# A graph network on one core: the spilled rows are gathered in batches of eight instead of one per unit of work

## Chip, cores and metric

One Trainium2 chip, one core of it. The metric is device time in microseconds (us) of one execution of the whole kernel; lower is better.

## What is computed

The graph has 12,500 nodes with 32 features each and 200,000 edges, sorted by the node that they point to. After a layer norm and a relu come twelve layers, all over the same edges:

```python
for W, b in lift:                       # 8 layers
    g = l2_normalize(segment_sum(h[src] * edge_weight[:, None], dst))
    h = l2_normalize(concat([h, g], axis=1) @ W + b)
for W, b in proj:                       # 4 layers
    g = segment_sum(h[src] * edge_weight[:, None], dst)
    h = tanh(concat([h, g], axis=1) @ W + b)
x = x + h
```

Then come a second layer norm and relu and one convolution, in which each edge has a radial network (64 hidden units) and products with spherical harmonics, its messages again added up by target node, and the sum with `x`.

## The kernel before

**Stages.** The kernel first sorts the edges into fixed slots (about 0 to 2.9 ms of the span), turns the sort into 0/1 matrices ("marks") that it stores in memory (to 3.4 ms), runs the twelve layers (3.4 to 8.7 ms, about 440 us each), and then the convolution (to the end).

**A layer.** Nearly all edges of a layer are handled in 100 units, five chunks of 20. For each unit the queue of SyncE loads two blocks of marks of 320 KB (L653). TensorE picks the source rows out of the feature matrix, which stays on chip, with 60 small matmuls (L1926), ScalarE copies them (L1621), TensorE turns them with 5 transposes (L1941), VectorE multiplies by the edge weights and splits the product into three bf16 parts (L1137, L1143, L1147, two halves each), and TensorE adds them up by target node with 20 matmuls (L1958). The last of these raises the semaphore `unit_added`. Software pipelining puts the 60 matmuls of unit n+1 ahead of the 20 of unit n-1. At the end of a chunk VectorE joins the sums (L1154) and TensorE clears them (L1949). On TensorE the units of a layer are written out one after the other; only the layer is a loop. VectorE, ScalarE and SyncE loop over chunks.

**The spilled edges.** Edges that found no slot are in up to 72 columns of 128. Their source rows are fetched from the copy of the features in memory (`table`) with one indirect DMA for each column (L768), on the GpSimd queue, in `gather_spilled`. The results, `spill_rows`, are used only after the 100 units: VectorE weighs them in nine batches of eight columns (`weigh_spilled`, L1178 to L1191) and TensorE adds them (L2003). GpSimd sends column t once t units of the layer are done: it waits for `unit_added`, then for its own earlier claim, then does a claim (L713, an addition of one element per partition that raises `spill_paced`), then issues the DMA. There is one turn of 72 columns in each layer of the profiled execution. The sort (L722, eight in a row) and the convolution (L786, twenty in a row) also issue indirect DMAs from GpSimd; the change does not touch them.

**Constants.** `SPILL_TURN, SPILL_BATCH = 72, 8`, `SPILL_BATCHES = 9`, `RING = 5` (slots for loaded marks, also the number that `unit_added` starts from), `UNITS = 100`.

Of the kernel before, what the change touches and what calls it, by code (L numbers as in the profile page):

```python
# [24 lines left out]
def build_gnn(nc, x, src, dst, edge_attr, edge_weight, lift_W, lift_b, proj_W, proj_b, w1, b1, w2, b2, out):  # L25
# [34 lines left out]
    UNITS = CHUNKS * STEPS  # L60
# [5 lines left out]
    SPILL_TURN, SPILL_BATCH, SPILL_RING = 72, 8, 2  # L66
    SPILL_BATCHES = SPILL_TURN // SPILL_BATCH
# [28 lines left out]
    RING = 5  # L96
# [2 lines left out]
    PICK_COLS = COLS_OF * CAP  # L99
    HALF_TILES = UNIT_TILES // 2  # L100
    MARKED_BY_ACT = 8
    SUMS_PER_BANK = 5
    SUM_BANKS = UNIT_TILES // SUMS_PER_BANK
    PARTS = 3
# [13 lines left out]
    assert QUARTERS * 4 == BLOCKS_PADDED and OUTS == 7  # L118
    LIFTS, PROJS = lift_W.shape[0], proj_W.shape[0]
    LAYERS = LIFTS + PROJS  # L120
    assert RING + SPILL_TURN < UNITS
    HIDDEN, RADIAL = w2.shape
    assert 2 * HIDDEN == LANES
    U = 8
# [46 lines left out]
    with ctx:  # L171
        def sb(name, shape, dt=F32):
            return ctx.enter_context(nc.sbuf_tensor(name, shape, dt))

        def sem(name):
            return ctx.enter_context(nc.semaphore(name))
# [59 lines left out]
        half_offsets = sb("half_offsets", [1, LANES * HALF_COLS], I32)  # L236
        unit_lanes = sb("unit_lanes", [LANES, 2, UNIT_TILES - MARKED_BY_ACT])
        trash_row = sb("trash_row", [LANES, LIST_COLS])[:, :]
# [98 lines left out]
        slot_row = carve(SLOT_TILES).bitcast(I32)  # L337
        lane_gap = message_words[:, 0:MARKED_BY_ACT * LANES // 2].bitcast(BF16).rearrange("p (t n) -> p t n", n=LANES)

# [80 lines left out]
        spill_dist_psum = psum[0:SPILL_PART, 7 * BANK + 256:7 * BANK + 256 + LANES]  # L420
        assert PICK_COLS * 3 <= BANK and SUMS_PER_BANK * PARTS * D <= BANK and SUM_BLOCKS * D <= BANK

# [71 lines left out]
        unit_added = sem("unit_added")  # L494
# [4 lines left out]
        spill_paced = sem("spill_paced")  # L499
# [191 lines left out]
        def _(pool):  # L691
# [20 lines left out]
            def claim(k, signal):  # L712
                g.tensor_tensor(claim_out[:, k:k + 1], claim_in[:, :], claim_in[:, :], ALU.add).then_inc(signal, 1)  # L713
# [41 lines left out]
            def gather_spilled(turn, i, stored, units):  # L755
                pool.wait_ge(table_stored, stored)
                pool.wait_ge(spill_used, turn * SPILL_BATCHES + SPILL_RING)
                claim(5, spill_load_claimed)
                g.dma_start(spill_rec, spill_records[:, bass.ds(i * SPILL_TURN, SPILL_TURN), :]).then_inc(spill_loaded, 16)
                pool.wait_ge(spill_load_claimed, turn + 1)  # L760
                for k in range(SPILL_BATCHES):
                    if k == 0:
                        pool.wait_ge(spill_loaded, 16 * turn + 16)
                    for t in range(k * SPILL_BATCH, (k + 1) * SPILL_BATCH):
                        pool.wait_ge(unit_added, units + RING + t)
                        pool.wait_ge(spill_paced, turn * SPILL_TURN + t + 1)
                        claim(6, spill_paced)
                        g.indirect_dma_start(out=spill_rows[:, t, :], out_offset=None, in_=table,  # L768
                                             in_offset=bass.IndirectOffsetOnAxis(
                                                 ap=spill_rec[:, t, 0:1].bitcast(I32), axis=0)  # L770
                                             ).then_inc(spill_gathered[k // 3], 16)

            with pool.Fori(0, LAYERS, 1) as layer:
                turns = pool.value_load(spill_turns[0:1, 0:1], min_val=1, max_val=MAX_SPILL_TURNS)
                base = pool.value_load(spill_bases[0:1, bass.ds(layer, 1)], min_val=0, max_val=LAYERS * MAX_SPILL_TURNS)
                with pool.Fori(0, turns, 1) as i:
                    gather_spilled(base + i, i, 16 * layer + 16, layer * UNITS)
# [34 lines left out]
        def _(dve):  # L812
# [273 lines left out]
            def make_marks(slot, at):  # L1086
                own = UNIT_TILES - MARKED_BY_ACT
                v.tensor_copy(unit_lanes[:, slot, :], slot_lane[:, bass.ds(at * UNIT_TILES, own)]).then_inc(lanes_copied, 1)
                dve.wait_ge(lanes_copied, at + 1)
                v.memset(waited[:, 0:1], 0.0)  # L1090
                v.tensor_scalar(mark_ring[:, 2 + slot, 0, :], source_ring[:, slot, :], own_lane[:, 0:1], None, ALU.is_equal,
                                saturate=False)
                v.tensor_tensor(mark_ring[:, 2 + slot, 1, 0:own * LANES].rearrange("p (t n) -> p t n", n=LANES),
                                columns[:, :].rearrange("p (a n) -> p a n", a=1).to_broadcast([LANES, own, LANES]),
                                unit_lanes[:, slot, :].rearrange("p (t a) -> p t a", a=1).to_broadcast(
                                    [LANES, own, LANES]), ALU.is_equal, saturate=False).then_inc(marks_made, 1)
# [53 lines left out]
            def join_chunk(j):  # L1150
                to = hg[:, bass.ds(j * UNIT_TILES, UNIT_TILES), D:2 * D].rearrange(
                    "p (k t) d -> p k t d", t=SUMS_PER_BANK)
                for k in range(SUM_BANKS):
                    joined = v.tensor_reduce(  # L1154
                        to[:, k, :, :], unit_sums[:, k, 0:SUMS_PER_BANK * PARTS * D].rearrange(
                            "p (t c d) -> p t d c", c=PARTS, d=D), AX, ALU.add)
# [403 lines left out]
        def _(act):  # L1560
# [23 lines left out]
            def mark_some(slot, at):  # L1584
                own = UNIT_TILES - MARKED_BY_ACT
                if not (isinstance(at, int) and at == 0):
                    act.wait_ge(marks_made_act, at)
                for t in range(MARKED_BY_ACT):
                    ins = a.activation(lane_gap[:, t, :], columns[:, :], ACT.Abs,
                                       bias=slot_lane[:, bass.ds(at * UNIT_TILES + own + t, 1)], scale=-1.0)  # L1590
                ins.then_inc(gaps_made, 1)
                act.wait_ge(gaps_made, at + 1)
                a.activation(waited[:, 1:2], ones[:, 0:1], ACT.Copy)
                a.activation(mark_ring[:, 2 + slot, 1, own * LANES:UNIT_COLS].rearrange("p (t n) -> p t n", n=LANES),
                             lane_gap[:, :, :], ACT.Relu, bias=ones[:, 0:1], scale=-1.0, saturate=False
                             ).then_inc(marks_made_act, 1)
# [224 lines left out]
        def _(pe):  # L1821
# [124 lines left out]
            def clear_unit_sums(joined):  # L1946
                pe.wait_ge(chunk_joined, joined + 1)
                for k in range(SUM_BANKS):
                    mm(unit_sums[:, k, 0:SUMS_PER_BANK * PARTS * D], zeros_bf[:, 0:LANES],  # L1949
                       zeros_bf[:, 0:SUMS_PER_BANK * PARTS * D], start=True, stop=True)  # L1950

# [208 lines left out]
```

## Time and profile before

| | |
|---|---|
| time, median of 3 runs (lowest to highest) | 12188.07 us (12184.14 to 12190.21) |
| the profiled execution: its time / its span | 12190.21 us / 12188.6 us |
| busy share of the span: TensorE, VectorE, ScalarE, GpSimd | 63%, 77%, 26%, 42% |
| indirect DMAs of spilled rows (L768) | 864, 12 layers of 72 |
| claims of all stages (L713) | 1199 |

The time is that of the program on the device; the span runs from the first to the last instruction of the program. Busy shares are averages over stages that differ: in the layers TensorE is busy seven to eight tenths, in the convolution VectorE nine tenths. In the profile PE is the TensorE matmul, PEld its weight load, DVE VectorE, ACT ScalarE, POOL GpSimd, SP SyncE.

### The profile page before, as it was taken

What the parts mean: (1) busy time and instruction counts of PE and PEld (TensorE: products, weight loads), DVE (VectorE), ACT (ScalarE), POOL (GpSimd) and SP (SyncE); (2) the same over time, 40 slices, a digit from 0 to 9 for tenths busy, and PEclk for the clock granted to TensorE, in tenths of its full rate; (3) what the DMA queues carried; (4) which work ended last, traced back from release to release, by engine and by line L of the source; (5) the groups of instructions that cost most, each with busy time, mean ns of one, the idle gap of its engine ahead of it and who ended that gap; (6) DMA issues with size and microseconds to landing.
All of it is one profiled execution on the core that took longest, in us unless ns stands there. A gap on an engine that the chain in (4) does not pass through costs nothing.

```text
span 12188.6 us, 344970 instructions
## 1 busy us (share of the span) xinstructions
PE 7737.3 (63%) x130026; PEld 5100.9 (42%) x130039; DVE 9368.7 (77%) x19419; ACT 3132.9 (26%) x7975; POOL 5125.8 (42%) x5783
## 2 busy tenths in 40 slices
PE   2444444430067787787787788778677777777773
PEld 1333333320056666666666666666322222222221
DVE  7666666654777777777777777777899999999995
ACT  0000000003722222222222222222244444444431
POOL 2666666651021121121122122112487777777771
PEclk8555555555588998898898899889555555555555
DMA  4000000004764554464464465556121222122221
GB/s 159 21 21 21 21 21 21 21 25 159 280 195 145 170 167 148 148 191 144 146 198 140 146 186 164 161 152 196 35 37 34 36 35 37 34 36 35 36 33 17
DMA packets 717801, 1210.30 MB, mean 99 GB/s; under 512 B 176136, under 2 KB 338731, under 8 KB 713491
## 3 DMA queue, kind: packets, MB, share of 16 engines
q1 hardware_dynamic: 433940, 1057.96, 27.3%
q0 software_dynamic: 146832, 68.64, 5.3%
q10 hardware_dynamic: 136012, 67.95, 2.3%
q8 instruction: 907, 14.86, 0.5%
q14 instruction: 110, 0.90, 0.0%
HBM read 1051.25 MB, written 140.48 MB: 98 GB/s over the span
## 4 chain that ended last, share of the span: by engine, by line
PE 32%; DVE 21%; issue 19%; DMA 3%; POOL 2%; DVEq 1%; ACT 0%; SPq 0%; another core or an unknown queue 0%; POOLq 0%; ACTq 0%
PE psum L1926 12%; PE psum L1958 9%; PE psum L1941 5%; DVE space L1438 3%; DVE space L1472 2%; DMA space<-src_rows 2%; DVE space L1434 2%; PE psum L2033 2%; DVE space L1406 2%; PE psum L2003 2%; DVE space L1483 1%; DVE space L1416 1%; DVE space L1471 1%; DVE space L1476 1%; POOL space L786 1%
## 5 line engine op out<-in xcount | busy, mean ns | idle before, releaser
L786 POOL DMA_INDIRECT space<-feature_table,space x2000 | 2419.2, 1210 | 615.6 <-issue 615.3
L713 POOL TENSOR_TENSOR claim_out<-claim_in 128x1 f32<-128x1 f32 x1199 | 240.0, 200 | 5482.2 <-DMA table<-space 2500.3
L1926 PE MATMUL psum<-space 128*32 128x125 fp8e4 x72000 | 1645.4, 223 | 514.6 <-issue 469.8
L1137 DVE TENSOR_TENSOR space<-psum,space 128x320 f32<-128x320 f32 x2400 | 1067.0, 486 | 1050.4 <-PE psum L1941 1043.3
L2049 PE MATMUL psum<-w_mix,space 64*128 64x448 f32 x4144 | 1841.5, 986 | 0.0
L1621 ACT ACTIVATE space<-psum 128x375 f32<-128x375 f32 x2400 | 924.9, 435 | 3198.6 <-PE psum L1926 3134.6
L722 POOL DMA_INDIRECT slots<-space x1568 | 1506.8, 961 | 450.1 <-issue 426.1
L1926 PEld LDWEIGHTS psum<-space 128*32 128x32 bf16 x72000 | 1172.9, 96 | 977.0 <-issue 971.6
L1958 PE MATMUL psum<-space 128*128 128x96 bf16 x24000 | 1254.4, 205 | 64.5 <-issue 35.1
L1958 PEld LDWEIGHTS psum<-space 128*128 128x128 fp8e4 x24000 | 1083.2, 96 | 203.0 <-issue 75.0
L1866 PE MATMUL psum<-space 128*128 128x100 bf16 x1568 | 295.0, 278 | 1300.7 <-DVE space L956 1138.7
L1147 DVE TENSOR_TENSOR space<-space 128x320 f32<-128x320 f32 x2400 | 1064.3, 485 | 0.0
L1143 DVE TENSOR_TENSOR space<-space 128x320 f32<-128x320 f32 x2400 | 1061.0, 483 | 0.0
L768 POOL DMA_INDIRECT space<-table,space x864 | 835.3, 967 | 394.1 <-issue 392.6
L1941 PE MATMUL psum<-identity,space 128*128 128x128 f32 x6000 | 887.3, 279 | 43.6 <-ACT space L1621 34.5
L1571 ACT ACTIVATE space<-psum 100x400 bf16<-100x400 f32 x392 | 197.6, 504 | 2332.3 <-remote 1585.7
L1866 PEld LDWEIGHTS psum<-space 128*128 128x128 bf16 x1568 | 198.7, 135 | 1390.8 <-DVE space L956 1191.7
L1434 DVE TENSOR_TENSOR space<-psum,space 128x512 f32<-128x512 f32 x1036 | 706.1, 682 | 67.3 <-remote 29.6
L1698 ACT ACTIVATE space<-space,b_col,w_col 128x256 f32<-128x256 f32 x518 | 310.2, 600 | 1692.7 <-PE psum L2049 1432.6
L1714 ACT ACTIVATE space<-columns,space 128x128 bf16<-128x128 f32 x2072 | 655.3, 387 | 186.5 <-issue 176.5
L2046 PE MATMUL psum<-space,ones_bf 3*128 3x448 bf16 x2072 | 553.8, 532 | 229.5 <-DVE space L1438 131.6
L1941 PEld LDWEIGHTS psum<-identity,space 128*128 128x128 f32 x6000 | 642.7, 142 | 61.6 <-ACT space L1621 47.4
(278 smaller groups left out, 12142.4 us busy)
## 6 DMA issues: line engine op xcount, KB each, us to landing
space<-marks SPq DMA_DIRECT2D x2400, 320.0 KB
space<-src_rows SPq DMA_DIRECT2D x102, 640.0 KB, 4.8
marks<-space SPq DMA_DIRECT2D x100, 640.0 KB, 3.1
space<-distances ACTq DMA_DIRECT2D x200, 320.0 KB
space<-block_ids SPq DMA_DIRECT2D x198, 200.0 KB
slots<-space SPq DMA_DIRECT2D x82, 448.0 KB, 9.9
space<-feature_table,space POOLq DMA_INDIRECT x2072
slots<-space POOLq DMA_INDIRECT x1608, 2.1
```

The costliest lines, as they stand in the source:

```text
L722: g.indirect_dma_start(out=slots, out_offset=bass.IndirectOffsetOnAxis(ap=stage_row[:, s, c:c + 1], axis=0), in_=stage[:, s, c, :], in_off ...
L768: g.indirect_dma_start(out=spill_rows[:, t, :], out_offset=None, in_=table, in_offset=bass.IndirectOffsetOnAxis(ap=spill_rec[:, t, 0:1].bi ...
L786: g.indirect_dma_start(out=gathered_rows[0:SLOTS, half, t, :], out_offset=None, in_=feature_table, in_offset=bass.IndirectOffsetOnAxis(ap= ...
L1137: v.tensor_tensor(row[:, half, :], slots_of_unit[:, half, :], slot_w[:, bass.ds(at * UNIT_TILES + k * HALF_TILES, HALF_TILES)].rearrange(" ...
L1143: v.tensor_tensor(left[:, half, :], row[:, half, :], tops[0][:, half, :], ALU.subtract).then_inc(left_split, 1)
L1147: v.tensor_tensor(least[:, half, :], left[:, half, :], tops[1][:, half, :], ALU.subtract).then_inc(least_split, 1)
L1434: v.tensor_tensor(prod_s[:, at, :, :], radial[:, bank, 0:MIX_S].rearrange("p t (u j) -> p t u j", j=2 * U), z[:, :, 0:2, :].rearrange("p t ...
L1621: a.activation(to[:, s0:s1, :, :], pair_picked[:, bank, 0:(s1 - s0) * PICK_COLS].rearrange("p (k c r) -> p k c r", k=s1 - s0, r=CAP), ACT.Copy
L1926: last = mm(pair_picked[D * g:D * (g + 1), bank, (s - s0) * PICK_COLS:(s - s0 + 1) * PICK_COLS], parts[:, q * SRC_PER_TILE + s, c, :], cel ...
L1941: last = nc.tensor.transpose(slots_of_unit[:, c * LANE_GROUPS:(c + 1) * LANE_GROUPS, :].rearrange("p t d -> p (t d)"), picked[:, q % 2, c, ...
L1958: last = mm(unit_sums[:, t // SUMS_PER_BANK, to:to + PARTS * D], mark_ring[:, q % RING, 1, t * LANES:(t + 1) * LANES], message_halves[:, q ...
L2049: last = mm(radial[:, 2 * ring + odd, 0:MIX_S + MIX_V], hidden[odd * HIDDEN:(odd + 1) * HIDDEN, slot, upper * LANES:(upper + 1) * LANES], ...
```

## The change

The constant `SPILL_PACE = 8` is new, and `gather_spilled` waits and claims once for a batch of eight columns instead of once for each column. Batch k (k = 0 to 8) goes out when 8k units of the layer are done; its eight indirect DMAs follow each other with nothing between them. The assert is fitted to the new last wait.

```diff
+    SPILL_PACE = 8
...
-    assert RING + SPILL_TURN < UNITS
+    assert RING + SPILL_PACE * (SPILL_BATCHES - 1) < UNITS
...
                 for k in range(SPILL_BATCHES):
                     if k == 0:
                         pool.wait_ge(spill_loaded, 16 * turn + 16)
+                    pool.wait_ge(unit_added, units + RING + SPILL_PACE * k)
+                    pool.wait_ge(spill_paced, turn * SPILL_BATCHES + k + 1)
+                    claim(6, spill_paced)
                     for t in range(k * SPILL_BATCH, (k + 1) * SPILL_BATCH):
-                        pool.wait_ge(unit_added, units + RING + t)
-                        pool.wait_ge(spill_paced, turn * SPILL_TURN + t + 1)
-                        claim(6, spill_paced)
                         g.indirect_dma_start(out=spill_rows[:, t, :], out_offset=None, in_=table,
                                              in_offset=bass.IndirectOffsetOnAxis(
                                                  ap=spill_rec[:, t, 0:1].bitcast(I32), axis=0)
```

## Rows read from the trace of the kernel before

**Rows 1.** The page's DMA queues: that of instruction fetches (packets, MB, share).
```profile
q8 instruction: 907, 14.86, 0.5%
```

**Rows 2.** The page, costliest groups: busy, mean ns | idle before, releaser.
```profile
L713 POOL TENSOR_TENSOR claim_out<-claim_in 128x1 f32<-128x1 f32 x1199 | 240.0, 200 | 5482.2 <-DMA table<-space 2500.3
...
L768 POOL DMA_INDIRECT space<-table,space x864 | 835.3, 967 | 394.1 <-issue 392.6
```

**Rows 3.** Waits, 3947 to 4085 us, units with gathers: us, times, longest.
```profile
POOL claim_out L713 <- PE psum L1958: 78.1, 38, 6.9
...
PE psum L1926 <- issue: 18.5, 39, 0.5
```

**Rows 4.** Half the units of the second layer: L1137, first and last start.
```profile
L1137 DVE TENSOR_TENSOR space<-psum,space x26: 480/486/492, 3962.3 to 4004.5; 128x320 f32<-128x320 f32 x26
...
L1137 DVE TENSOR_TENSOR space<-psum,space x12: 480/486/492, 4130.9 to 4145.5; 128x320 f32<-128x320 f32 x12
...
L1137 DVE TENSOR_TENSOR space<-psum,space x55: 480/481/492, 4127.9 to 4210.5; 128x320 f32<-128x320 f32 x55
```

**Rows 5.** Timeline of PE around the layer's last gather: start, us, what.
```profile
4127.03 1.16 PE L1926 MATMUL psum<-space 128*32 128x125 fp8e4 x46
4128.69 0.42 PE L1926 MATMUL psum<-space 128*32 128x125 fp8e4 x14 [0.50 <-issue]
...
4130.58 1.04 PE L1926 MATMUL psum<-space 128*32 128x125 fp8e4 x60
...
4133.08 1.04 PE L1926 MATMUL psum<-space 128*32 128x125 fp8e4 x60
...
4140.87 0.90 PE L1958 MATMUL psum<-space 128*128 128x96 bf16 x17 [1.52 <-issue]
```

**Rows 6.** Timeline of POOL: two gathers in a row, and the last one.
```profile
4082.62 0.96 POOL L768 DMA_INDIRECT space<-table,space  x1 [0.45 <-issue]
...
4083.96 0.96 POOL L768 DMA_INDIRECT space<-table,space  x1 [0.15 <-issue]
...
4127.34 0.96 POOL L768 DMA_INDIRECT space<-table,space  x1 [0.45 <-issue]
```

**Rows 7.** Timeline of PE and PEld around those two gathers in a row.
```profile
4083.32 0.88 PE L1926 MATMUL psum<-space 128*32 128x125 fp8e4 x34
...
4083.93 0.13 PEld L1926 LDWEIGHTS psum<-space 128*32 128x32 bf16 x2 [0.15 <-issue]
...
4084.70 0.13 PEld L1926 LDWEIGHTS psum<-space 128*32 128x32 bf16 x3 [0.64 <-issue]
...
4085.45 0.56 PE L1926 MATMUL psum<-space 128*32 128x125 fp8e4 x24 [0.49 <-issue]
...
4087.82 1.76 PE L1926 MATMUL psum<-space 128*32 128x125 fp8e4 x60
```

**Rows 8.** Stretches: length, busy of PE, PEld, DVE, ACT, POOL, PEclk, DMA share, GB/s.
```profile
4082.00:4086.00 4.00, 2.99 (x84) 2.23 (x81) 2.35 (x6) 0.26 (x1) 2.29 (x4) 1.00 0.87 275
4086.00:4090.00 4.00, 3.45 (x68) 2.67 (x68) 4.00 (x10) 1.36 (x4) 0.00 (x0) 0.57 0.52 136
```

**Rows 9.** Timeline of POOL: first and last of eight in the sort.
```profile
1500.01 0.98 POOL L722 DMA_INDIRECT slots<-space  x1 [0.15 <-issue]
...
1508.88 0.96 POOL L722 DMA_INDIRECT slots<-space  x1 [0.31 <-issue]
```

**Rows 10.** Timelines of POOL and PE in the convolution, twenty gathers in a row.
```profile
10023.11 1.19 POOL L786 DMA_INDIRECT space<-feature_table,space  x1 [0.18 <-issue]
10024.60 1.20 POOL L786 DMA_INDIRECT space<-feature_table,space  x1 [0.31 <-issue]
...
10024.27 0.80 PE L2069 MATMUL psum<-space 128*128 128x32 bf16 x24 [3.78 <-DVE space L1490]
```

**Rows 11.** All gathers of the second layer, and the first use of their rows.
```profile
L768 POOL DMA_INDIRECT space<-table,space x72: 958/962/1310, 3871.2 to 4127.3; - x72
...
4217.55 0.69 DVE L1178 TENSOR_TENSOR space<-space 128x512 f32<-128x512 f32 x1 [0.23 <-DVE space L1169]
```

## The prediction, made before the changed kernel was run

> **What bounds the kernel now.** I read the page first, then the waits and timelines of one stage. The change touches only the twelve layers, some 440 us each. There the groups on the page [rows 2] show what the change can save on GpSimd: 864 gathers and 864 of the 1199 claims, in front of which the engine sat idle. GpSimd bounds nothing in a layer. The waits of a stretch with gathers [rows 3] show the direction: the claim waits for the matmul that ends a unit (L1958), and nobody waits for GpSimd by any semaphore. The rows are first used at 4217.55 us, 90 us after the last gather was issued [rows 11]. So by the waits alone, when they are fetched is of no account.
>
> The same rows hold a hint against that: 39 times in these 138 us, about once a unit, TensorE stopped for up to 0.5 us at L1926 and waited for "issue", that is for nothing the profile shows. So I compared units with a gather to units without. In each layer columns 0 to 71 go out with the first 72 units, and the last 28 units have none; the work is the same. VectorE does each unit at L1137 in two halves, the second 0.4 us after the first [rows 4]. So 26 halves from 3962.3 to 4004.5 are 13 units, (42.2 - 0.4) / 12 = 3.48 us apart. The 12 halves right after the last gather are six units, (14.6 - 0.4) / 5 = 2.84 us apart. All 27 steps without gathers, one chunk border among them, take 82.6 us, 3.06 each. The 71 steps with gathers and three borders take 4127.3 - 3871.2 = 256.1 us, 3.61 each [rows 11]; 72 such steps are 260 us.
>
> The timeline of TensorE shows how [rows 5, 6]. The gather starts at 4127.34. TensorE gets through 46 of the 60 matmuls, stops, and goes on at 4128.69, 1.35 us after the gather's start; the weight loads of this stretch show the same stop with a few instructions in its middle. The next unit, with no gather, does its 60 matmuls in 1.04 us without a stop, and the one after that starts 4133.08 - 4130.58 = 2.50 us later. **A gather from GpSimd costs TensorE 3.48 - 2.50 = 0.98 us**, though they share no data. TensorE's instructions in a layer are written out, 170 for the 85 matmuls of a unit with their weight loads, and are fetched as they are needed: 907 packets carry 14.86 MB [rows 1], and waits of the same kind without any gather (1.52 us at 4140.87 [rows 5]) look like fetches that came late. My reading: while GpSimd works on an indirect DMA, TensorE gets hardly any new instructions, and lives on what it has queued.
>
> The Trainium skill ("SBUF — State Buffer", section "SBUF: two separate sides") says of the engine side that only VectorE and GpSimd contend, and that TensorE never waits on anyone. By that rule the gathers would cost TensorE nothing and the change would leave the time at 12,188; the trace does not agree, with 3.48 us against 2.50 us a unit.
>
> **The change part by part.** *Claims and waits removed.* 756 claims of 0.2 us [rows 2] and as many waits go. GpSimd is idle over half of each unit (0.96 + 0.19 of 3.48 busy), so this is worth nothing; uncovered it would be 151 us, but nobody waits for it. The idle time moves to the end of each batch. *Queue.* Behind the waiting instruction on GpSimd there are only more gathers and the next layer's record load, which waits for the layer's end anyhow. SyncE's queue isn't passed by anything. The last batch goes out at unit 64 instead of the last column at unit 71, so the first use has even more slack. The bytes are the same.
>
> *Eight gathers in a row.* The layers before have no eight in a row. The sort has [rows 9]: 8.87 us for 7 steps, 1.27 apart. The price for TensorE must be bounded. From below: the following ones cost nothing because TensorE is stopped once and then served between them. From above: TensorE stands for the whole batch. The nearest rows are 39 pairs in this stage, 1.34 to 2.4 us apart, that the waits at chunk borders push together. In one of them [rows 6, 7], gathers at 4082.62 and 4083.96, TensorE ran 32 weight loads from its queue, then did 2 at 4083.93, 3 at 4084.70, and went on freely at 4085.45, 1.49 us after the start of the second. So between two close gathers it gets about five matmuls, 0.09 us of work. I take this upper end: each following gather costs 1.27 - 0.09 = 1.18 us, a batch 0.98 + 7 x 1.18 = 9.2 us, where eight single ones cost 7.8.
>
> *The pace between batches.* Now comes the larger loss. Units with single gathers have no other waits: 3.48 is 2.50 + 0.98. Units without gathers don't run at 2.50 but at 2.84 just after one and at 3.06 over the whole stretch, because of the late fetches. At present the single gathers hide this; between batches it will show.
>
> *The clock.* After the pair above the granted clock fell from 1.00 to a mean of 0.57 over 4 us, and L1926 took 1.76 us instead of 1.04 [rows 7, 8]. A stop of nine us will do it too. At the lower level TensorE runs at 1.04 / 1.76 = 0.59 of its pace. 0.57 over 4 us is 3.4 us at half, so 3.4 x 0.41 = 1.4 us for each batch; that is the lower end, since the stop here is longer.
>
> *Sum for a layer.* Without any gathers the first 72 units would take 72 x 3.06 = 220 us. Units soon after a stop do better, 2.84; half of the 0.22 I put down to the chunk border in the other figure (an estimate from these two rows), so 72 x 0.11 = 8 us come off: 212. Nine batches add 9 x (9.2 + 1.4) = 95.4; one of them, that at unit 40, falls into the wait at a chunk border and hides about 3. New: 304.4. Now: 72 x 3.61 = 260. Difference +44.5 us a layer, +534 in twelve. The profiled execution took 12190.21 (its span 12188.6 and 1.6 around it), 2 us above the median of the runs shown, so **12,190 + 534 = 12,724; I say 12,725 us.**
>
> **Rivals.** (1) *Amortised, faster.* The batch stops TensorE once and lets instructions through between gathers. With 212 us for the units, the batches may add up to 260 - 212 = 48 us, 5.3 a batch, before the change turns slower: the deciding point is (5.3 - 0.98) / 7 = 0.62 us for each following gather. At nothing for them: 212 + 9 x 0.98 = 221, 12 x 39 = 468 us faster, 11,720; at half of 0.62 about 11,960. For it speaks the convolution: there GpSimd gathers twenty in a row 1.5 us apart, and TensorE did 24 matmuls in 0.80 us at 10024.27, with the gathers of 10023.11 and 10024.60 on either side [rows 10]. So a gather does not stop TensorE everywhere; the convolution is a loop, where the instructions may be at hand. Against it: the pair in the layers.
> (2) *Linear, slower by less.* Each gather costs 0.98 wherever it is, and the clock holds: 212 + 71 - 3 = 280, +20 x 12 = +240, 12,430. If the late fetches also vanish in the rest that a batch gives (2.50 a unit for 63 units, 21 us less): 259, the time of now, which makes part of the next case.
> (3) *No change.* By the waits alone, or if gains and losses cancel: 12,188.
>
> **How the numbers follow.** I give my forecast 0.60, the linear rival 0.20, the amortised one 0.13, no change 0.07. A difference under 0.2% (24 us) is about what can't be told from none. So faster 0.13, same 0.07, slower 0.80. The likeliest case itself spans 12,450 to 13,000: below, the batch at 9.2 without the clock and with units of 2.70; above, gathers 1.49 apart as in the convolution (+0.22 x 7 x 108 = +166) and 1 us more of half clock for each batch (+108). The range must hold 8 in 10, so it takes in the linear rival and some of no change: 12,200 to 13,000.
>
> **What would show it.** In the profile after: L768 still 864, L713 443; gathers 1.27 us apart in eights. In each batch TensorE should be nearly empty for nine us, L1926 broken into handfuls with "issue" before them, and the waits PE L1926 <- issue should grow several times. PEclk should dip after each batch, and the layers' slices show it. Units between batches should lie 2.5 to 2.9 us apart with single waits of 1 to 2 us. The convolution and the sort should be unchanged to a few us. The forecast is wrong if TensorE does whole units within a batch, which would be rival 1, or if the clock stays at 1.00.

## The result, and the profile after

The changed kernel takes **12,914.63 us** (median of four runs, 12,894.70 to 12,926.64) where the kernel before takes 12,189.14 (12,184.14 to 12,197.38, four runs beside it): a ratio of **1.0597, interval 1.0580 to 1.0613**, or 725 us slower. The forecast was 12,725, with 12,200 to 13,000 as the range. The profiled execution after has a span of 12,881.8 us, a little under the others.

The page after: costliest groups (busy, mean ns | idle before, releaser) and granted clock in 40 slices. All lines of the kernel are one further on than before, so L1926 is now L1927, L1958 is L1959, L1137 is L1138:
```profile
PEclk9999999995678787787787787787755565555555
L714 POOL TENSOR_TENSOR claim_out<-claim_in 128x1 f32<-128x1 f32 x443 | 94.8, 214 | 6431.4 <-DMA table<-space 2772.0
L1138 DVE TENSOR_TENSOR space<-psum,space 128x320 f32<-128x320 f32 x2400 | 1065.8, 485 | 1769.1 <-PE psum L1942 1740.1
L1959 PE MATMUL psum<-space 128*128 128x96 bf16 x24000 | 1472.1, 214 | 472.3 <-issue 410.8
L1927 PE MATMUL psum<-space 128*32 128x125 fp8e4 x72000 | 1483.7, 230 | 310.0 <-issue 304.1
L769 POOL DMA_INDIRECT space<-table,space x864 | 845.3, 978 | 268.8 <-issue 266.0
```
The reader is to see that the gathers are the same 864 and cost GpSimd 10 us more [rows 2], that 756 claims are gone as meant, that the clock reads 7 and 8 in the layers' slices instead of 8 and 9, and that the loss is elsewhere: VectorE at L1138 now waits 1740 us for TensorE's results. Before, the clock and the same group read as follows on the page:
```profile
PEclk8555555555588998898898899889555555555555
L1137 DVE TENSOR_TENSOR space<-psum,space 128x320 f32<-128x320 f32 x2400 | 1067.0, 486 | 1050.4 <-PE psum L1941 1043.3
```
The twelve layers last from the first start of this line to its last. Before, by that line's own instructions (count: duration min/median/max, first and last start):
```profile
L1137 DVE TENSOR_TENSOR space<-psum,space x2400: 473/482/493, 3430.3 to 8547.3; 128x320 f32<-128x320 f32 x185
```
And after, the same view for all layers, then for the first 72 units of the second layer and for its last 28:
```profile
L1138 DVE TENSOR_TENSOR space<-psum,space x2400: 475/481/493, 3390.8 to 9237.9; 128x320 f32<-128x320 f32 x185
...
L1138 DVE TENSOR_TENSOR space<-psum,space x145: 477/481/493, 3880.5 to 4196.2; 128x320 f32<-128x320 f32 x145
...
L1138 DVE TENSOR_TENSOR space<-psum,space x55: 477/481/493, 4196.2 to 4278.7; 128x320 f32<-128x320 f32 x55
```
The stage of the layers went from 5117.0 to 5847.1 us: **+730, all of the loss.** The last 28 units take 82.5 us, as before [rows 4]; the first 72 take 315.7 us where they took 258.3. What comes behind the layers is as it was (3641 us before, 3644 after). What lies ahead of them was 40 us shorter in this execution; its length varied from 3362 to 3430 us over the fourteen profiles of this study, though no edit touches it.

A batch in the trace after, GpSimd's timeline, first two gathers and last (start, us, what [idle before]):
```profile
4416.01 0.97 POOL L769 DMA_INDIRECT space<-table,space  x1
4417.29 0.95 POOL L769 DMA_INDIRECT space<-table,space  x1 [0.30 <-issue]
...
4424.80 0.94 POOL L769 DMA_INDIRECT space<-table,space  x1 [0.31 <-issue]
```
and TensorE's through the same time:
```profile
4416.20 0.80 PE L1927 MATMUL psum<-space 128*32 128x125 fp8e4 x42
4417.31 0.29 PE L1927 MATMUL psum<-space 128*32 128x125 fp8e4 x4 [0.30 <-issue]
...
4420.29 0.39 PE L1927 MATMUL psum<-space 128*32 128x125 fp8e4 x5 [0.50 <-issue]
...
4426.74 0.48 PE L1959 MATMUL psum<-space 128*128 128x96 bf16 x4 [1.70 <-issue]
4427.47 0.66 PE L1959 MATMUL psum<-space 128*128 128x96 bf16 x6 [0.25 <-issue]
...
4429.33 1.49 PE L1927 MATMUL psum<-space 128*32 128x125 fp8e4 x60
```
TensorE spends its queue (42 matmuls), and then for ten us gets a handful of one to five matmuls at a time, mostly 0.75 us apart, each with "issue" ahead of it: 32 in all, about four for each gather. The rows left out are of the same kind. It runs freely again from 4427.47, 11.5 us after the batch began. The granted clock through the same batch (stretches; columns as in [rows 8]):
```profile
4420.00:4426.00 6.00, 2.05 (x16) 1.13 (x17) 0.00 (x0) 0.49 (x1) 4.52 (x5) 0.51 0.14 14
4426.00:4433.00 7.00, 6.00 (x152) 5.03 (x155) 2.87 (x7) 1.16 (x3) 0.00 (x0) 0.69 0.40 105
```
and through the first 72 units of the second layer:
```profile
3880.50:4196.20 315.70, 227.94 (x6142) 185.08 (x6135) 185.85 (x445) 57.48 (x144) 73.08 (x81) 0.83 0.54 152
```
A mean of 0.51 over 6 us is 5.9 us at the half level (1.2 GHz), 0.69 over 7 us is 4.3 more: 10.2 us at half for this batch, of which under 4 fall behind the stop, into work (L1927 took 1.49 us at 4429.33 instead of 1.04). In the 72 units 0.17 x 2 x 315.7 = 107 us at half, 11.9 a batch.

### The profile page after: what moved, and what is told of

The parts are those of the page before. It is cut to its first block, busy times and chain, and to the rows that moved or that the text cites. A ratio compares the mean times of both kernels' runs of the same rounds, so it can differ in the third digit from the quotient of the medians.

```text
span 12881.8 us, 342702 instructions
## 1 busy us (share of the span) xinstructions
PE 7922.8 (62%) x130026; PEld 5298.1 (41%) x130039; DVE 9363.2 (73%) x19419; ACT 3162.7 (25%) x7975; POOL 4996.6 (39%) x5027
## 3 DMA queue, kind: packets, MB, share of 16 engines
q0 software_dynamic: 146832, 68.64, 5.9%
q8 instruction: 907, 14.86, 0.5%
## 4 chain that ended last, share of the span: by engine, by line
PE 29%; DVE 21%; issue 16%; another core or an unknown queue 7%; DMA 3%; POOL 2%; DVEq 1%; ACT 1%; SPq 0%; POOLq 0%; ACTq 0%
PE psum L1927 10%; PE psum L1959 8%; PE psum L1942 6%; DVE space L1439 3%; DVE space L1472 2%; DVE space L1473 2%; PE psum L2034 2%; DMA space<-src_rows 2%; DVE space L1435 2%; DVE space L1407 1%; PE psum L2004 1%; DVE space L1417 1%; DVE space L1484 1%; DVE space L1477 1%
## 5 line engine op out<-in xcount | busy, mean ns | idle before, releaser
L714 POOL TENSOR_TENSOR claim_out<-claim_in 128x1 f32<-128x1 f32 x443 | 94.8, 214 | 6431.4 <-DMA table<-space 2772.0
L1138 DVE TENSOR_TENSOR space<-psum,space 128x320 f32<-128x320 f32 x2400 | 1065.8, 485 | 1769.1 <-PE psum L1942 1740.1
L1622 ACT ACTIVATE space<-psum 128x375 f32<-128x375 f32 x2400 | 952.4, 435 | 3886.4 <-PE psum L1927 2877.6
L1959 PE MATMUL psum<-space 128*128 128x96 bf16 x24000 | 1472.1, 214 | 472.3 <-issue 410.8
L1927 PE MATMUL psum<-space 128*32 128x125 fp8e4 x72000 | 1483.7, 230 | 310.0 <-issue 304.1
L1959 PEld LDWEIGHTS psum<-space 128*128 128x128 fp8e4 x24000 | 1199.3, 101 | 716.8 <-issue 608.4
L1927 PEld LDWEIGHTS psum<-space 128*32 128x32 bf16 x72000 | 1165.2, 101 | 619.7 <-issue 613.1
L1942 PE MATMUL psum<-identity,space 128*128 128x128 f32 x6000 | 964.7, 296 | 359.5 <-ACT space L1622 346.6
L1942 PEld LDWEIGHTS psum<-identity,space 128*128 128x128 f32 x6000 | 700.3, 151 | 407.1 <-ACT space L1622 387.5
```

What stands on the lines that cost most here:

```text
L1138: v.tensor_tensor(row[:, half, :], slots_of_unit[:, half, :], slot_w[:, bass.ds(at * UNIT_TILES + k * HALF_TILES, HALF_TILES)].rearrange(" ...
L1622: a.activation(to[:, s0:s1, :, :], pair_picked[:, bank, 0:(s1 - s0) * PICK_COLS].rearrange("p (k c r) -> p k c r", k=s1 - s0, r=CAP), ACT.Copy
L1927: last = mm(pair_picked[D * g:D * (g + 1), bank, (s - s0) * PICK_COLS:(s - s0 + 1) * PICK_COLS], parts[:, q * SRC_PER_TILE + s, c, :], cel ...
L1942: last = nc.tensor.transpose(slots_of_unit[:, c * LANE_GROUPS:(c + 1) * LANE_GROUPS, :].rearrange("p t d -> p (t d)"), picked[:, q % 2, c, ...
L1959: last = mm(unit_sums[:, t // SUMS_PER_BANK, to:to + PARTS * D], mark_ring[:, q % RING, 1, t * LANES:(t + 1) * LANES], message_halves[:, q ...
```

## The experiments

"First 72 units" below is the time from the first to the 73rd start of VectorE's unit work, a mean over the twelve layers, which I took from each trace; "pairs", "fours" and "eights" are how many gathers go out together. In the two kernels with 72 gathers over 96 units, only 54 and 52 of them fall into the first 72 units.

| kernel | us (runs) | to before | first 72 units |
|---|---|---|---|
| before, beside these runs | 12,137 to 12,144 | | 256.3 (profile of before) |
| no gathers (memset in their place) | 11,693.71 (1) | -450 | 217.7 |
| no gathers, five claims a unit | 11,681.98 (1) | -456 | 216.6 |
| plain DMAs from GpSimd, eights | 11,706.06 (1) | -438 | 217.1 |
| plain DMAs from SyncE, eights | 11,833.39 (1) | -311 | 229.2 |
| pairs | 12,480.41 (1) | +336 | 284.1 |
| fours | 12,840.69 (1) | +698 | 312.7 |
| eights (the change) | 12,914.63 (4) | +725 | 315.3 |
| eights, a claim ahead of each | 12,696.33 (1) | +554 | 299.6 |
| eights, five claims ahead of each | 11,871.19 (1) | -266 | 234.2 |
| singles, half the rows each | 12,141.35 (1) | -1 | 254.7 |
| singles, spread over 96 units | 12,042.11 (6) | -101 | 240.2 |
| singles over 96 units, threes at the borders | 12,166.48 (12) | +29 | 244.5 |
| plain DMAs in the convolution | 12,121.56 (1) | -16 | 254.0 |

The change was timed against 12,189 on another chip; differences in the table are to the runs beside each kernel. The last kernel has the layers of before, and there its first 72 units take 254.0 us and not 256.3; so two us of a difference to 256.3 may be the chip's.

### Are the gathers the cause at all? (no gathers)

```diff
-    g.indirect_dma_start(out=spill_rows[:, t, :], ..., in_=table, in_offset=...)
+    g.memset(spill_rows[:, t, :], 1.0)
```
with the waits and the claim once in eight units, as the change has them.

> Leaves the gathers of the spilled rows in the twelve layers out: GpSimd fills the rows with a constant instead (0.1 us each), so the spilled edges add wrong values; all else as before. Theory (a gather from GpSimd stops TensorE's supply of instructions): the first 72 units of a layer run like the quiet last 28, 3.06 us each, 220 us instead of 257, so about 37 x 12 = 440 us less than before: 11,750. Rival (gathers cost nothing by themselves, and only the batching hurts by its waits): the time of before, 12,190.

Measured: 11,693.71 us. The gathers before cost the kernel 450 us though nothing waits for GpSimd by any semaphore. TensorE's waits in the layers (us, times, longest), and its timeline where it waits without any gather:
```profile
PE psum L1924 <- issue: 162.1, 188, 2.2
...
PE psum L1956 <- issue: 120.7, 141, 2.2
```
```profile
4004.27 0.56 PE L1956 MATMUL psum<-space 128*128 128x96 bf16 x9 [0.95 <-issue]
...
4022.72 0.90 PE L1956 MATMUL psum<-space 128*128 128x96 bf16 x17 [1.57 <-issue]
```
What is left are the late fetches, 329 waits in the stage's 4661 us; between the two shown there is one more, at 4013.52, so here they come 9.2 us apart. The queue of fetches moves 14.86 MB in 907 packets, 16.4 KB each. The Trainium skill ("Advanced Engine Details and Errata", section "ISA Cache") speaks of cache lines of 16 KB or 256 instructions, of two such lines, and of 128 KB on TensorE. The trace agrees on the line: 907 packets have that size, and at 170 instructions in 2.50 us a line lasts 3.8 us by this estimate; of the 328 distances between these waits 68 are of 4 to 6 us and 148 of 8 to 10 us, near one and two lines with a wait. How many lines TensorE holds no run shows.

### Which part of a gather does it? (plain DMAs on GpSimd, on SyncE)

```diff
-    g.indirect_dma_start(out=spill_rows[:, t, :], ..., in_=table, in_offset=...)
+    g.dma_start(spill_rows[:, t, :], table[t * LANES:(t + 1) * LANES, :])
```

> As the changed kernel, batches of eight every eight units, but each column is a plain DMA of 128 neighbouring rows from the GpSimd queue, not an indirect one, so the rows are the wrong ones; the bytes are the same. Theory A (what stops TensorE is GpSimd writing the DMA's descriptors, indirect or not): each takes 0.6 us instead of 0.95, about 0.9 apart, a batch is 7 us of stop plus 2.7 for the clock, 212 + 9 x 9.2 = 295 us for 72 units against 257: 12,190 + 38 x 12 = 12,640. Theory B (only an indirect DMA does it): like a layer without gathers, 11,750.

> The same plain DMAs of 16 KB in eights every eight units, but from SyncE's queue, behind its loads of marks; SyncE's loop over chunks is written out. Rows are the wrong ones, bytes the same. Theory (GpSimd stops TensorE, not the traffic): no stops inside a batch, the granted clock stays at 1.00, 11,750 plus what the eight issues hold up the marks (under 3 us a batch, 300 us in all). Rival (the traffic of the gathered rows stops TensorE): stops and half clock as in the changed kernel, 12,900.

Measured: 11,706.06 and 11,833.39 us. The group of GpSimd's plain DMAs in the first:
```profile
L769 POOL DMA_DIRECT2D space<-table x864 | 458.8, 539 | 29.5 <-issue 25.5
```
They are just as many, write as many rows, and come in eights closer together than the gathers; GpSimd's DMA queue moves the same 146,832 packets and 68.64 MB. Yet the first 72 units take 217.1 us, as with none. So neither GpSimd's writing of a DMA nor the traffic stops TensorE: **only a DMA with indices does.** The second kernel, with the loop over chunks written out for SyncE, is slower than the first; the difference lies in the first 72 units (229.2 us a layer against 217.1), and its cause is open. It is still 311 us under before.

### Is it GpSimd being busy? (no gathers, five claims a unit)

```diff
+    for r in range(5):
+        pool.wait_ge(spill_paced, (turn * SPILL_TURN + t) * 5 + r + 1)
+        claim(6, spill_paced)
+    g.memset(spill_rows[:, t, :], 1.0)
```

> Leaves the gathers out like no_gathers, but GpSimd does five claims for every unit (1.5 us of small additions and waits) in their place, still one wait for unit_added each. Theory (only the indirect DMA stops TensorE): as without gathers, about 450 us under before, 11,700. Rival (any work of GpSimd does it): 12,150.

Measured: 11,681.98 us. GpSimd's groups, 4655 claims in place of 443:
```profile
L713 POOL TENSOR_TENSOR claim_out<-claim_in 128x1 f32<-128x1 f32 x4655 | 1044.5, 224 | 5316.7 <-DMA table<-space 2511.7 <-PE psum L1956 1299.5 <-DVE space L985 632.7
```
More work on GpSimd than the gathers were, and no cost: its ordinary instructions leave TensorE alone.

### Does a smaller gather stop TensorE for less? (singles, half the rows)

```diff
-    out=spill_rows[:, t, :],             ap=spill_rec[:, t, 0:1]
+    out=spill_rows[0:LANES // 2, t, :],  ap=spill_rec[0:LANES // 2, t, 0:1]
```

> As before, one gather a unit, but each fetches only 64 of the 128 rows (the other half of the spilled rows keeps what was there). Theory A (the stop lasts as long as GpSimd works through the indices): the indirect DMA takes 0.5 to 0.6 us instead of 0.96 and the stop falls to about half, 12,190 - 12 x 20 = about 11,950. Theory B (the stop is fixed for each indirect DMA): as before, 12,150 to 12,190.

Measured: 12,141.35 us, as before. The group of the gathers on the page:
```profile
L769 POOL DMA_INDIRECT space<-table,space x864 | 781.9, 905 | 390.6 <-issue 365.2
```
and the timeline of TensorE and GpSimd around one of them:
```profile
3905.52 0.90 POOL L769 DMA_INDIRECT space<-table,space  x1 [0.45 <-issue]
...
3906.82 0.37 PE L1927 MATMUL psum<-space 128*32 128x125 fp8e4 x11 [0.47 <-issue]
```
Half the rows take 0.905 us of GpSimd instead of 0.967, and TensorE goes on 1.30 us after the gather's start where it was 1.35 [rows 5]. The stop is nearly all fixed, one price per DMA.

### How does it grow with the batch? (pairs, fours)

```diff
+    if t % 2 == 0:
+        pool.wait_ge(unit_added, units + RING + t)
+        pool.wait_ge(spill_paced, turn * (SPILL_TURN // 2) + t // 2 + 1)
+        claim(6, spill_paced)
```
(with 4 for the fours).

> The change with batches of two every two units. Theory: the second of a pair costs 1.18 us where a single one costs 0.98, so 36 x 0.2 = 7 us a layer, +86 us in all, if the clock holds: 12,280; up to 12,500 if it falls at times. Rival (the loss comes from the lost claims or the order of the waits and not from the length of the stop): as much as with eight, 12,900. Rival (neighbouring gathers share a stop): under 12,100.

> The change with batches of four every four units. Eight cost +725 us against before, two +336. Theory (the supply stops for the whole batch, then the granted clock is low for a while): between the two, 12,600 to 12,800 where before takes about 12,150. Rival (each batch costs a fixed sum beside the gathers): then half as many batches as with two cost less, under 12,400.

Measured: 12,480.41 and 12,840.69 us. Nearly half of the loss is there with pairs (336 of 725) and nearly all with fours. The pairs are far above the 12,280 of a clock that holds, and just under the 12,500 put down for one that falls at times. In their timeline TensorE's block of 60 falls into four pieces instead of two, over 3.4 us:
```profile
3968.89 1.15 PE L1927 MATMUL psum<-space 128*32 128x125 fp8e4 x47
...
3971.98 0.29 PE L1927 MATMUL psum<-space 128*32 128x125 fp8e4 x5 [0.46 <-issue]
```
The stretch of the first 72 units:
```profile
3857.00:4140.00 283.00, 230.44 (x6133) 186.47 (x6136) 185.99 (x444) 55.99 (x144) 89.25 (x108) 0.93 0.57 169
```
A clock of 0.93, so 0.07 x 2 x 283 = 40 us at half a layer where before had about 10 (0.98 over 258). Pairs already bring the clock down. The fours came out above what I had put down (12,600 to 12,800): with the first gather of a batch at 0.98 us, each following one costs 1.43 us ((312.7 - 217.7) / 18 = 5.28 a batch), and 1.41 in the eights (97.6 / 9 = 10.84). The price of a following gather is the same in fours and eights. In the pairs the second costs 0.86 (66.4 / 36 = 1.84), and a single 0.54 in all (38.6 / 72), since the late fetches hide behind its stop.

### Do the missing claims matter? (eights, a claim ahead of each)

```diff
     for t in range(k * SPILL_BATCH, (k + 1) * SPILL_BATCH):
-        pool.wait_ge(unit_added, units + RING + t)
+        if t % SPILL_BATCH == 0:
+            pool.wait_ge(unit_added, units + RING + t)
         pool.wait_ge(spill_paced, turn * SPILL_TURN + t + 1)
         claim(6, spill_paced)
```

> The change with its batches of eight, but with the wait for its own claim and the claim kept ahead of each of the eight gathers, as before the change; only the waits for units are taken out. Theory (the claims are nothing to TensorE, only the gathers' spacing counts): as slow as the changed kernel or slightly slower, 12,850 to 13,050, since the gathers lie 1.6 us apart instead of 1.25 and the batch is longer. Rival (the dropped claims are what hurts): 12,190.

Measured: 12,696.33 us. This missed: I had expected gathers 1.6 us apart and a little more than the change's time, as the batch gets longer; it was some 170 us less. Timelines of GpSimd and of TensorE in a batch:
```profile
4420.11 0.96 POOL L769 DMA_INDIRECT space<-table,space  x1 [0.15 <-issue]
...
4421.45 0.96 POOL L769 DMA_INDIRECT space<-table,space  x1 [0.15 <-issue]
```
```profile
4420.04 0.29 PE L1959 MATMUL psum<-space 128*128 128x96 bf16 x3 [0.41 <-issue]
4420.77 0.56 PE L1959 MATMUL psum<-space 128*128 128x96 bf16 x5 [0.44 <-issue]
```
The gathers are 1.34 us apart instead of 1.25, and that gave 1.7 us a batch ((315.3 - 299.6) / 9). In the five rows from 4419.29 to 4422.23 a handful comes each 0.75 us, where the change's batch leaves some out (1.70 us ahead of 4426.74); but later in this batch TensorE waits 2.16 and 1.05 us too, so why 0.09 us do so much is open. The rival, that the lost claims and not the batch do the harm (12,190), fell too: with all claims back the loss is still 554 us.

### Eights with long gaps (five claims ahead of each)

```diff
+    for r in range(5):
+        pool.wait_ge(spill_paced, (turn * SPILL_TURN + t) * 5 + r + 1)
+        claim(6, spill_paced)
     g.indirect_dma_start(...)
```
with the wait for `unit_added` once in eight, and the gathers 2.9 us apart (median), so that a batch lasts 20 us, the work of eight units.

> The change with its batches of eight, but five claims ahead of each gather, so that the gathers of a batch lie about 2.6 us apart instead of 1.25. Theory (what makes the batch dear is that the stops join up, so TensorE stands for whole stretches and its clock falls): the stops come apart, the clock holds, and a batch costs 8 x 0.98 again; with the late fetches hidden in the batch the time is about that of before, 12,100 to 12,250. Rival (sending eight for one wait costs by itself, whatever the spacing): 12,700 or more, as with one claim ahead of each.

Measured: **11,871.19 us, 266 under before and under both kernels** (a single run; the stage of the layers took 4869 us against 5117). That was better than expected. TensorE's waits from 3778 to 3850 us, with 23 gathers, and this stretch by engine:
```profile
PE psum L1928 <- issue: 3.3, 10, 0.5
PE psum L1960 <- issue: 2.6, 4, 1.6
```
```profile
3778.00:3850.00 72.00, 63.71 (x1968) 52.81 (x1957) 59.16 (x143) 17.93 (x47) 53.84 (x141) 1.00 0.66 198
```
and the same two views of before, 4000 to 4072, with 20 gathers:
```profile
PE psum L1926 <- issue: 9.5, 20, 0.5
```
```profile
4000.00:4072.00 72.00, 60.10 (x1720) 47.98 (x1722) 52.08 (x124) 15.28 (x40) 23.74 (x41) 1.00 0.64 188
```
Before, each gather stops TensorE at L1926. Here 10 waits there and 4 at L1960, late fetches among them, stand against 23 gathers, and 1968 matmuls are done instead of 1720. The timeline shows both sorts (a gather that stops the block of 60, and one that doesn't):
```profile
3823.16 0.97 POOL L770 DMA_INDIRECT space<-table,space  x1 [0.27 <-issue]
3824.45 0.38 PE L1928 MATMUL psum<-space 128*32 128x125 fp8e4 x12 [0.47 <-issue]
...
3829.52 1.04 PE L1928 MATMUL psum<-space 128*32 128x125 fp8e4 x60
3830.75 1.23 POOL L770 DMA_INDIRECT space<-table,space  x1 [0.27 <-issue]
3832.02 1.04 PE L1928 MATMUL psum<-space 128*32 128x125 fp8e4 x60
```
The unit from 3829.52 to 3832.02 holds a gather and takes 2.50 us, as if there were none. I sorted the units with one gather by where it starts against the start of the block of 60. Starts of up to 1.2 us after it give medians of 3.4 to 3.5 us a unit (80 units, only six of them at 0.3 to 0.6 us), starts of 1.2 to 1.8 us 2.5 (some 180 units), and later ones, whose stop can reach into the next block, 2.9 to 3.0. Before, some 755 of the 864 gathers start at 0.3 to 0.6 us, since each waits for `unit_added`, and there the median is 3.49. A likely reason is that what TensorE has queued lasts longer there: 40 instructions of L1960 take 1.04 us, as 120 of L1928 do. This is argued from the traces; no kernel moved a single gather within its unit.

### Do single gathers hide the late fetches? (singles, spread; threes at the borders)

```diff
-    pool.wait_ge(unit_added, units + RING + t)
+    pool.wait_ge(unit_added, units + RING + 4 * t // 3)
```

> The opposite of the change: single gathers as before, but column t waits for unit 4t/3, so that every fourth unit has none and the last goes out at unit 94 of 100. Theory: a gather's stop of 0.98 us also hides TensorE's late fetches of instructions, which cost about 0.5 a unit only where no gather is near. So the units without a gather run at 2.50 to 2.6 instead of 3.0: 72 x 3.48 + 28 x 2.55 instead of 72 x 3.48 + 28 x 3.0, 12 us a layer with chunk borders counted, up to 150 us faster than before. Rival (late fetches cost the same wherever the quiet units are): no change.

Measured: 12,042.11 us, ratio 0.9915 (0.9898 to 0.9933), that is 8 us a layer where 12 were expected. (The second layers of the two profiles, 328.6 against 340.9 us, differ by 12, but that of before comes from another chip.) The same 72 gathers, three in four units: a unit with one takes 3.46 us (median), and in the stretch with gathers one without takes 2.50, with no late fetch. TensorE's waits in the second layer, first of this kernel:
```profile
PE psum L1926 <- issue: 33.1, 72, 0.5
```
The longest is 0.5 us: 72 gathers, 72 stops, and not one late fetch in 328 us. Then 57 gathers in singles and five threes, four of them at the chunk borders, where TensorE waits anyhow, and one at unit 95 (`UNIT_OF_COLUMN` is a list made for it):
```diff
-    pool.wait_ge(unit_added, units + RING + t)
+    pool.wait_ge(unit_added, units + RING + UNIT_OF_COLUMN[t])
```

> As spread34, with another choice of units: at each of the four inner chunk borders, where TensorE waits for the joined sums, three gathers go out together after unit 20, 40, 60 and 80 and none after the next; the other columns lie thinner over the rest (about two in three units), three at unit 95. Theory (a stop within a wait for VectorE is free): up to 70 us faster than spread34, 1.2 to 1.5% under before. Rival (three in a row bring the clock down after each border, four times a layer, 48 x 1.4 to 2.7 us): as fast as spread34 or 60 us slower, within 1% of before.

Measured: 12,166.48 us, ratio 1.0025 (1.0017 to 1.0034), 130 us worse than the spread singles, each against its own runs of before. Stretches of the first 72 units, of the spread kernel and of this one:
```profile
3843.00:4083.00 240.00, 207.86 (x6112) 169.47 (x6105) 185.51 (x444) 55.09 (x144) 65.56 (x108) 1.00 0.65 198
```
```profile
3809.00:4053.00 244.00, 208.97 (x6097) 171.37 (x6088) 184.53 (x441) 55.34 (x144) 62.30 (x102) 0.97 0.62 193
```
The clock is 0.97 instead of 1.00: three close gathers cost more than the border's wait hides, and pull the clock down as well. The first 72 units are 4.3 us slower, the last 28, with two of the threes, 6.8 (94.8 against 88.0).

### Do loops suffer? (plain DMAs in the convolution)

```diff
-    g.indirect_dma_start(out=gathered_rows[0:SLOTS, half, t, :], ..., in_=feature_table, in_offset=...)
+    g.dma_start(gathered_rows[0:SLOTS, half, t, :], feature_table[t * SLOTS:(t + 1) * SLOTS, :])
```

> The kernel before, with the 2000 indirect gathers of the convolution as plain DMAs of 125 neighbouring rows from GpSimd's queue, so the convolution sees the wrong rows. Theory (where TensorE loops over the same instructions, a gather does not stop it, and VectorE sets the pace): within 30 us of before. Rival (gathers stop TensorE there as well): over 100 us faster, and the waits of TensorE for issue fall.

Measured: 12,121.56 us, 16 us less. All 2000 gathers of that stage, back to back in twenties, cost at most that, where 864 in the layers cost 450. The time alone could mean that VectorE, nine tenths busy there, hides the stops. But TensorE's own waits in the profile of before, 8700 to 12,000 us, with 1975 gathers, are few:
```profile
PE psum L2069 <- issue: 23.5, 9, 4.7
...
PE psum L2046 <- issue: 2.7, 13, 0.6
```
That is 22 waits for "issue" and 26 us, and with plain DMAs in the same stretch it is 12 waits and 27.5 us. So in this stage the gathers hardly stop TensorE. That it is the loop which makes the difference fits both stages, but is argued: no kernel had the layers' units in a loop.

## Why the prediction was right, and where its steps missed

**The direction and the mechanism held.** The waits said that nobody waits for GpSimd, and by them 12,188 stood. The reading from 3.48 against 2.50 us a unit was right in kind: without gathers the kernel is 450 us faster. Its wording, "while GpSimd works on an indirect DMA", is what the runs bear out, and the word indirect does all the work: plain DMAs and claims cost nothing. The Trainium skill ("SBUF — State Buffer", section "SBUF: two separate sides") says of the engines' ports to that memory that TensorE never waits on anyone. The kernels with plain DMAs and claims agree (217.1 and 216.6 us for 72 units). Where the DMA has indices TensorE does wait (256.3), but for "issue", which the profile ties to no port; the prediction took a rule on ports for one on the whole engine.

**The sum.** Its terms for a layer, as forecast and as measured over the twelve: units without gathers 212 us, measured 217.7 (+5.7; the rebate of 8 us for the chunk border was too large); nine batches 92.4 net of the border, measured 315.3 - 217.7 = 97.6 (+5.2); the state before 260, measured 256.3 (+3.7: the second layer, on which it rested, is the slowest of the twelve with 258.3, and the 72nd step, put at the mean of 3.61, came to 2.2). The difference is thus 59.0 instead of 44.5, 174 us in twelve layers; some 22 more are between the end of a layer and the next. 534 + 174 + 22 = 730, the stage's loss. The 22 are hardly the change's: from the last unit of a layer to the next layer it is 97.6 us after and 95.3 in the profile of before, but 97.9 in the kernel with plain DMAs in the convolution, whose layers are those of before. No term was off by much, but all three erred to one side of a small difference between large ones.

**The batch.** 9.2 us of stop and 1.4 of clock were forecast, 10.6; 10.8 came. The gathers were 1.25 us apart (1.27 forecast). Five matmuls between two gathers came near the mean of four: the handfuls come 0.75 us apart, and some are left out. The clock term was called a lower end and was one: 10 to 14 us at half a batch instead of 3.4, though most of it lies in the stop itself, where it costs little. What falls behind the restart is some 3 to 7 us, an estimated 1.2 to 2.9 us of loss by the factor 0.41. That the batch still came to 10.8 has some luck in it: the shares of stop and clock in it were not measured apart.

**The signs to look for.** Right were the counts of L768 and L713, the handfuls with "issue", the dips in PEclk, and the convolution. Wrong was that the waits PE L1926 <- issue would grow several times: they fell from 469.8 us to 304.1, and L1958's rose from 35.1 to 410.8. A batch is longer than a unit, so the stop passes from one line to the next; both together went from 505 to 715 us. Part of the rest has another name. TensorE before L1942, as the page has it after:
```profile
L1942 PE MATMUL psum<-identity,space 128*128 128x128 f32 x6000 | 964.7, 296 | 359.5 <-ACT space L1622 346.6
```
Before, this was 34.5 us. ScalarE is not slow here; it waits itself. TensorE and ScalarE in the batch that begins at 4055.80:
```profile
4059.39 0.25 PE L1927 MATMUL psum<-space 128*32 128x125 fp8e4 x3 [0.49 <-issue]
...
4067.85 1.33 PE L1942 MATMUL psum<-identity,space 128*128 128x128 f32 x5 [8.21 <-ACT space L1622]
```
```profile
4061.62 0.49 ACT L1622 ACTIVATE space<-psum 128x375 f32<-128x375 f32 x1 [9.13 <-remote]
4067.41 0.39 ACT L1622 ACTIVATE space<-psum 128x250 f32<-128x250 f32 x1 [5.30 <-remote]
```
All 60 matmuls of the unit are on record by 4059.64, and at the start of a chunk no matmul of L1959 lies between. Yet ScalarE's two copies, which wait only for L1927's signals, start at 4061.62 and 4067.41 ("remote" stands where the profile can't name who ended a wait). By the semaphore's own records the second signal came at 4067.39, 7.75 us after the end of the matmul that gives it. Before, 822 of the 2400 signals of L1926 came 0.3 to 1.6 us late in this sense; without gathers, with claims alone and with plain DMAs none was over 0.04 us late. So a gather delays what TensorE signals too, or TensorE's records stand too early while it lasts; either way the stop appears under the next line's name, and a step about one line should have been one about the engine.

Right, too, was the sign of the units between batches: from 17 us after the first gather of a batch to the next batch they lie 2.90 us apart (mean; median 2.50), and 40 of the 126 waits for "issue" there last 0.9 to 1.9 us.

**The rivals.** The amortised one needed 0.62 us or less for each following gather. Taking the first at 0.98, measured is (10.84 - 0.98) / 7 = 1.41. The linear one (12,430) needed the clock to hold, and pairs already broke that. What no case held: that the gap between gathers decides, and it seems their place in the unit. The same eights cost +725 at 1.25 us, +554 at 1.34 and -266 at 2.9.

**Open.** Why a DMA with indices holds up TensorE's instructions, and its signals or only their records; whether a loop over units would escape it; and whether a single gather moved to another place in its unit would be free, as the sorting of units suggests. The 11,871 us rest on one run.

## What to carry to other kernels

When an engine stops for "issue" once a unit, compare units that differ in one thing, however unrelated its data: the waits by semaphore can't show a cost that comes through the supply of instructions. Where TensorE's code is written out, don't issue indirect DMAs back to back; keep them some 3 us apart (2.9 us was best here, in one run), and try to let them not start just ahead of or early in a dense block of short matmuls. And try the spacing before the count: here the same DMAs cost from 184 us over none at all (450 - 266) to 1,175 (450 + 725).

## What the runs showed of the hardware that was not expected

- Where TensorE's code is written out, it goes on 1.3 us after the start of a DMA with indices from GpSimd (864 of them cost 450 us); the same DMA without indices (0.54 us on GpSimd instead of 0.97) costs nothing. In the convolution, a loop, 1975 with indices left 22 waits.
- While such a DMA is worked on, TensorE's signals to ScalarE are on record up to 1.6 us after its matmuls, and 7.75 in a batch of eight; without such DMAs at most 0.04.
- In a batch of them TensorE gets one to five matmuls each 0.75 us, in the pairs, the eights and the eights with claims.
- The stop is paid per DMA: 64 rows instead of 128 take 0.905 us instead of 0.967 and change nothing.
- A stop can hide a late fetch: with three single gathers in four units there was no wait over 0.5 us in a layer, while without gathers TensorE waited 329 times in twelve layers, up to 2.2 us.
